# Four buffers instead of two for the lists of source numbers, loaded three legs ahead, in the one-hot pass of a four-layer graph network

**Profiler page.** One profiled execution on the slowest core, in us unless ns is written; L12 is line 12 of the kernel. 1 busy time (PEld: TensorE's weight loads), 2 busy tenths in 40 slices (PEclk: granted clock), 3 DMA queues, 4 the chain that ended last, 5 costly groups with the idle time before them and its releaser, 6 DMA issues. The chain is left out here.

```text
span 9174.8 us, 256266 instructions
## 1 busy us (share of the span) xinstructions
PE 6695.5 (73%) x61749; PEld 5700.8 (62%) x61755; DVE 5579.0 (61%) x14982; ACT 4878.7 (53%) x13233; POOL 5804.0 (63%) x5857
## 2 busy tenths in 40 slices
PE   5547676878980798798898798798556665566664
PEld 1545555657970797797797797797445554455554
DVE  6865555555550666666666666666556667466667
ACT  3013334435440665665665665665566674466664
POOL 0566557757757774774774774774577774677773
PEclk8558888988995899899899899899777888778787
DMA  1235553435533775785784784774466673566663
GB/s 40 62 110 160 157 155 101 120 80 168 146 81 108 229 240 142 234 241 143 232 241 138 233 241 140 235 241 141 148 181 192 190 204 98 153 189 190 190 197 98
DMA packets 1221610, 1511.32 MB, mean 165 GB/s; under 512 B 206525, under 2 KB 806113, under 8 KB 1205014
## 3 DMA queue, kind: packets, MB, share of 16 engines
q1 hardware_dynamic: 1013494, 1055.75, 37.0%
q0 software_dynamic: 207712, 450.99, 19.9%
HBM read 1276.37 MB, written 229.67 MB: 164 GB/s over the span
## 5 line engine op out<-in xcount | busy, mean ns | idle before, releaser
L1988 POOL DMA_INDIRECT rings<-rows_key,pick x2682 | 2616.9, 976 | 1321.2 <-issue 746.2
L1245 POOL DMA_INDIRECT bigDEF<-rows_key_value,idx x1664 | 1646.9, 990 | 690.2 <-issue 656.8
L2117 PE MATMUL wide<-bigDEF,bigC 128*128 128x128 bf16 (+2 forms) x32256 | 1832.1, 215 | 340.6 <-DVE bigC L2203 148.3
L2117 PEld LDWEIGHTS wide<-bigDEF,bigC 128*128 128x128 bf16 x32256 | 1681.5, 100 | 508.8 <-issue 454.0
L2228 DVE TENSOR_TENSOR bigDEF<-bigDEF,part 128x128 f32 (+1 forms) x3576 | 1014.3, 284 | 996.5 <-PE part L2082 385.9
L2082 PE MATMUL part<-rings 128*128 128x128 f32 (+1 forms) x7152 | 1098.8, 293 | 564.6 <-ACT rings L2016 419.5
L2082 PEld LDWEIGHTS part<-rings 128*128 128x128 f32 (+1 forms) x7152 | 938.5, 187 | 635.9 <-issue 573.9
L2001 ACT COPY pick<-pairs 128x3 int32 (+1 forms) x1192 | 222.0, 189 | 1935.9 <-PE part L2082 1660.0
L2008 ACT ACTIVATE rings<-iota,pairs 128x128 f32<-128x128 f32 x3576 | 1173.2, 391 | 27.1 <-PE part L2082 21.8
L1988 POOL DMA_INDIRECT rings<-rows_hidden,pick x894 | 863.9, 966 | 457.9 <-issue 241.1
L2139 PE MATMUL lump<-bigDEF,bigC 128*128 128x256 f32 x3840 | 936.8, 388 | 20.5 <-DVE bigDEF L2189 20.3
(11 more groups left out here) (425 smaller groups left out, 10233.1 us busy)
## 6 DMA issues: line engine op xcount, KB each, us to landing
bigC<-sheaf_hots SPq DMA_DIRECT2D x1152, 256.0 KB
rings<-in_attr SPq DMA_DIRECT2D x2235, 64.0 KB
bigC<-sheaf_attr SPq DMA_DIRECT2D x120, 1024.0 KB
walk_value<-bigDEF SPq DMA_DIRECT2D x416, 256.0 KB
rings<-walk_value SPq DMA_DIRECT2D x416, 256.0 KB
rings<-sheaf_steps SPq DMA_DIRECT2D x192, 256.0 KB
sheaf_hots<-bigC SPq DMA_DIRECT2D x192, 256.0 KB
bigB<-sheaf_hots SPq DMA_DIRECT2D x192, 256.0 KB
```

Source lines behind the costliest of these rows:

```text
L1245: e.indirect_dma_start(gbuf[:, g, r, :], None, table, bass.IndirectOffsetOnAxis(ap=c.idx[:, g, r:r + 1], axis=0)).then_inc(c.gathered[g].s ...
L1988: e.indirect_dma_start(gbuf[:, draw(n), r, 0:width], None, table, bass.IndirectOffsetOnAxis(ap=c.pick[:, draw(n), r:r + 1], axis=0)).then_ ...
L2117: last = e.matmul(to, hot, terms, start=x < LOT and x % batch == 0 and j == 2, stop=x >= MARCH - LOT, skip_group_check=True)
```

**Old kernel.**

- time, median of 3 runs: 9178.54 us (9175.41 to 9179.11)
- the profiled execution, its own time: 9176.64 us
- its span: 9174.8 us
- PE busy: 6695.5 us (73%)
- PE weight loads busy: 5700.8 us (62%)
- POOL busy: 5804.0 us (63%)
- DVE busy: 5579.0 us (61%)
- ACT busy: 4878.7 us (53%)
- granted TensorE clock, mean: 0.85
- DMA, mean: 165 GB/s

**Reference program.**

```python
def gcn_conv(h, W, b):
    h = h @ W
    msg = h[src] * norm[:, None]
    agg = jax.ops.segment_sum(msg, dst, num_segments=n)
    return agg + b
h = jax.nn.relu(gcn_conv(x, W1, b1))
return gcn_conv(h, W2, b2)
...
x = _layernorm(x + _L0_gnn_ref(x, edge_index, ...), axis=-1)
x = _layernorm(x + _L1_gnn_ref(x, edge_index, ...), axis=-1)   # one segment sum
x = _layernorm(x + _L2_gnn_ref(x, edge_attr_128, ...), axis=-1) # five segment sums
x = _layernorm(x + _L3_gnn_ref(...), axis=-1)                  # two attention layers
```

**Change tried.** The lists of source numbers get four buffers (`NEAR = 4`) and four semaphores instead of two. The load that is issued before the store of block k is that of leg k+3 instead of k+1; it waits, as before, until block k-1 is made. Three lists instead of one are loaded at the start. The buffers lie at another place of `rings`, behind the gather buffers of width 64, in part in the room of `ebuf`, which this pass does not use.

```diff
+NEAR = 4
...
-    c.steps = [gate(f"steps{i}", 0) for i in range(2)]
+    c.steps = [gate(f"steps{i}", 0) for i in range(NEAR)]
...
-    r.near = [c.rings[:, at + k * 512:at + (k + 1) * 512].bitcast(I16) for k in range(2)]
+    if width == HID:
+        at = DRAWS * BUNCH * width
+        r.near = [c.rings[:, at + k * 512:at + (k + 1) * 512].bitcast(I16) for k in range(NEAR)]
+        assert at + NEAR * 512 <= (DRAWS + DEEP) * tile
...
-    def leg_after(i, h, k):
-        return (i, h, k + 1) if k + 1 < LEGS else (*later(i, h), 0)
+    def leg_after(i, h, k, n):
+        return (i, h, k + n) if k + n < LEGS else (*later(i, h), k + n - LEGS)
...
             def load_near(i, h, k):
-                _hold(e, c.hot, (legs(i, h, k) - 1) * 2, c.tick_sp)
-                e.dma_start(room.near[k % 2], dram.steps.rearrange("(q a) x -> q (a x)", a=LEG)[
-                    bass.ds(legs(i, h, k), 1), :].to_broadcast([P, LEG * P])).then_inc(c.steps[k % 2].sem, 16)
+                _hold(e, c.hot, (legs(i, h, k) + (1 - NEAR)) * 2, c.tick_sp)
+                e.dma_start(room.near[k % NEAR], dram.steps.rearrange("(q a) x -> q (a x)", a=LEG)[
+                    bass.ds(legs(i, h, k), 1), :].to_broadcast([P, LEG * P])).then_inc(c.steps[k % NEAR].sem, 16)
...
-                if exists(*leg_after(i, h, k)[0:2]):
-                    load_near(*leg_after(i, h, k))
+                if exists(*leg_after(i, h, k, NEAR - 1)[0:2]):
+                    load_near(*leg_after(i, h, k, NEAR - 1))
                 keep_hots(i, h, k)
...
             if fresh:
-                load_near(0, 0, 0)
+                for k in range(NEAR - 1):
+                    load_near(0, 0, k)
...
             def make_hots(i, h, k):
-                _hold(e, c.steps[k % 2], i * (LEGS * 16) + (h * (LEGS // 2) + k // 2 + 1) * 16, c.tick_dve)
+                _hold(e, c.steps[k % NEAR], i * (2 * LEGS // NEAR * 16) + (h * (LEGS // NEAR) + k // NEAR + 1) * 16, c.tick_dve)
```

More of the change, by code:

```diff
@@ L2182, in make_hots @@
                     e.tensor_scalar(room.hots[:, k % HELD, r * size:(r + 1) * size],
-                                    room.near[k % 2][:, r * size:(r + 1) * size], c.node[:, 0:1], None, ALU.is_equal
+                                    room.near[k % NEAR][:, r * size:(r + 1) * size], c.node[:, 0:1], None, ALU.is_equal
                                     ).then_inc(c.hot.sem, 1)
@@ L2309, in _mixed @@
         for g in c.steps:
-            g.passed(16 * SHEAVES * LEGS // 2)
+            g.passed(16 * SHEAVES * LEGS // NEAR)
     for b in range(shelves):
```

**Forecast.** No engine was full; VectorE's list waits bound the block-making pass, with GpSimd's gathers next. 20 x 7.3 = 146 us plus some at the ends, less new waits, made about 150 us: 9028 us, 8 times in 10 between 9000 and 9090.

**Outcome.** Faster: a run takes 1.4% less time than it did.

| | before | after |
|---|---|---|
| time, median | 9178.83 us (9175.41 to 9180.29) | 9054.74 us (9025.72 to 9057.4) |
| ratio | | 0.9858, 95% interval 0.9838 to 0.9878 |
| span of the profiled execution | 9174.8 us | 9055.5 us |

What follows compares the result with a forecast made beforehand.

Steps and rivals of the forecast that it cites:

- The waits lie on the path: VectorE waits, drains late, and PE stands for the drain.: In the loop making one-hot blocks, VectorE waits 146 us for lists, then drains; PE stands 5.50 us for this drain.
- A list needs more than one leg time and less than three.: Lists get about three leg times (3.8 us each) to land instead of one, so the waits should vanish.
- I expect nothing back for the number of bytes: The queue's transfers stay the same, so the whole 7.3 us per sheaf comes out: 30.5 to 23.2 us.
- What bounds the pass next is GpSimd, at 22.2 us per sheaf.: GpSimd's gathers, busy time plus issue, set a floor of 22.2 us per sheaf, just below the expected 23.2 us.
- 20 x 7.3 us in the loop, and some at the ends.: Twenty sheaves give 146 us, plus some of the remaining 26 us at the loop's ends: about 150 us in sum.
- The feared end, stores that come free too late,: Earlier lists share engines with stores and gathers; VectorE waits as long for a store to free its block: 9200 us.

**Why the prediction was right, and what it mis-sized.**

The main cause: the kernel became 124 us faster (9178.8 to 9054.7 us) because VectorE no longer waits for the lists, 173 us in the pass before and 3 us after. The lead did it and nothing else: with four buffers at the new place and the lists one leg ahead the kernel took 9172.9 us, and with two legs ahead 9061.3 us. The forecast was 9028 us, 150 us less; direction and mechanism held, and the gain was forecast a fifth too large (150 for 124 us).

- *"The waits lie on the path: VectorE waits, drains late, and PE stands for the drain."* Right. A sheaf took 30.66 us before and 25.11 us after, and PE's wait for the drain went from 118.0 to 57.5 us in 18 sheaves.

- *"A list needs more than one leg time and less than three."* Right. A late list took 4.4 to 4.6 us from its issue to the first comparison of it, and two legs of lead were enough. Its own bytes explain that only in part: with an eighth of the bytes and one leg of lead these were 3.7 to 3.8 us, each late list still made VectorE wait 2.9 us in place of 3.6 us, and the kernel took 9144.7 us. The Trainium skill says in SBUF — State Buffer, "The DMA setup-cost knee", that every transfer pays a roughly fixed time of about 2 us, mostly for its completion. The traces agree in kind alone, as most of the time stays when seven eighths of the bytes are gone; no run shows how much of the 3.7 us is fixed, since with full and with small lists a 256 KB store was issued 0.61 us ahead of each late list on the same queue.

- *"I expect nothing back for the number of bytes", so 7.3 us per sheaf come out.* This is the term that was mis-sized: it measured 5.55 us. 7.28 us of waits went and 1.73 us came back, 1.34 us of it as idle time ahead of VectorE's additions (72.9 to 97.0 us in 18 sheaves). It was the bytes: with lists of an eighth of their size, still three legs ahead, that idle time was 75.5 us, a sheaf took 23.96 us and the kernel 9020.2 us, 35 us less by the medians and 27 us by the means of all executions. They act on the register loads with the additions' places: these took 93.9 us in the 18 sheaves before, 119.1 us after, and 97.4 us with the small lists; and with these loads moved ahead of the marks the idle time moved along (86.6 us ahead of the marks, where 2.3 us had stood). With one leg of lead it did not matter whether the lists were full or small (93.9 and 94.5 us). The share of DMA time during these loads, worked out from the packets of the traces, was 0.59 before, 0.84 after and 0.56 with the small lists, which fits lists that used to move while VectorE stood waiting and now move while it loads registers. But that share alone does not explain it: with one load of 18 words per sheaf and the drain first it was 0.85, and 18 words took 5.2 us, no more than three times the 1.74 us of six words before. How a list's bytes lengthen a register load stays open.

- *"What bounds the pass next is GpSimd, at 22.2 us per sheaf."* Not reached. After the change its gathers are 17.3 us busy and 5.0 us in issue per sheaf, and another 2.7 us it waits for the next indices. What sets the pass is VectorE alone, once its register loads are counted. The table splits VectorE's time per sheaf (us, in 18 sheaves of each trace, each column worked out from the starts and ends of its instructions and its sequencer's):

| kernel | sheaf | instructions | register loads with no instruction beside them | gaps over 0.25 us | shorter gaps |
|---|---|---|---|---|---|
| before | 30.66 | 16.22 | 2.22 | 6.57 | 5.65 |
| after | 25.11 | 16.32 | 3.42 | 0.34 | 5.02 |
| small lists, three legs ahead | 23.96 | 16.38 | 2.27 | 0.32 | 4.99 |
| drain before the last two blocks | 24.36 | 16.47 | 2.80 | 0.24 | 4.85 |
| drain by ScalarE | 24.42 | 15.11 | 3.84 | 0.32 | 5.14 |
| marks of 64 columns | 24.74 | 14.47 | 4.99 | 0.25 | 5.02 |
| drain first, one load of 18 words | 23.91 | 16.29 | 3.50 | 0.17 | 3.95 |

After the change the long gaps, which are waits for another engine or for a DMA, are 0.34 us of 25.11 us (two in 18 sheaves), and the shorter ones did not grow, so neither PE's wait for the drain nor its granted clock sets the pass. The table also says why the attempts on it gave so little: marks shorter by 1.86 us gave 0.37 us, because 1.57 us more of the register loads stood uncovered, and the drain given to ScalarE (1.41 us) gave 0.69 us for the same reason. Draining two blocks earlier gave 0.75 us with the same work, 0.62 us of it in shorter uncovered loads.

- *"20 x 7.3 us in the loop, and some at the ends."* 24 additions of a lump, 23 steps, gave 118.3 us: 18 x 5.55 = 99.9 us in the middle, the remaining 18.4 us in the first two and the last three steps, the last of which make no blocks.

- *The feared end, stores that come free too late,* did not happen: VectorE's wait ahead of the blocks, lists apart, stayed 22 to 25 us in 18 sheaves.

What stays open: how the bytes of the lists lengthen the register loads, and why those of six words ahead of the third bunch did not grow (1.74 us before, 1.72 us after, where those ahead of the first went from 1.70 to 2.33 us and those ahead of the fifth from 1.78 to 2.55 us); how much of a late list's time is its own; and the single execution at 9025.7 us.

**What to carry to other kernels.**

Where an engine stops twice in a period for a small load that was issued one step earlier, ask for it two steps earlier: it costs a buffer, and here two legs gave all that three gave. Don't book the whole wait as gain, even when the same bytes move: the engine that stood idle was also out of the way of the transfer, and its own register loads then meet it. And when the wait is gone, look for the next limit with the sequencer's rows beside those of the engine: a register load runs beside the instructions issued ahead of it, does not count as busy, and shows as idle time put down to others. Work that only covers such a load gives little when it is cut: 1.41 and 1.86 us less of VectorE's work gave 0.69 and 0.37 us, while draining first and loading all 18 places at once made the best kernel, 9028.8 us.

**What the runs showed of the hardware that was not expected.**

VectorE's loads of words from SBUF into registers take 0.31 us for one word, 1.74 us for six and 5.2 us for eighteen, some 0.29 us for each further word. They can be slower beside list traffic: with the same instructions in the same order, the 54 loads of six words in 18 sheaves took 97.4 us with lists of 32 KB (DMA share 0.43 in these sheaves) and 119.1 us with 256 KB (0.67), and the idle time ahead of the additions was 4.2 and 5.4 us per sheaf. They run beside the instructions issued ahead of them: marks shorter by 33.4 us in 18 sheaves let 28.1 us more of idle time show. Put in one load of 18 words instead of three of 6, they left nearly the same idle time in sum (110.3 against 117.4 us in 18 sheaves).

The releaser of that idle time is not to be trusted: the profile put 0.4 us of it down to PE before and 36.6 us after, and all but one wait of 4.0 us stayed with the register loads when they were moved.
